# A fused perceiver, delta-attention and expert kernel: combine weights spread by DMA, cross norms on ScalarE, the first two norms of the recurrence in one factor

**Profiler page.** The page is one execution under the profiler, slowest core; times in us unless marked ns, Lnnn a source line. Parts: engine busy times, 40 slices in busy tenths (PEclk is TensorE's granted clock), DMA queues, the critical chain, the costliest instruction groups (busy, mean ns, idle before and its releaser), DMA issues.

```text
span 799.0 us, 15736 instructions
## 1 busy us (share of the span) xinstructions
PE 646.9 (81%) x6704; PEld 436.3 (55%) x6704; DVE 483.0 (60%) x1164; ACT 247.4 (31%) x543; POOL 95.1 (12%) x127
## 2 busy tenths in 40 slices
PE   2676890468789999787798699986989799999995
PEld 1433470247678877655597677775534344444442
DVE  4788654577778445557738833558567754445442
ACT  1222420475131432553443034214323122222221
POOL 2344530330000011110200001111020000000000
PEclk9777896685559999988759659966999999999998
DMA  9975013000000000000000050000000000000001
GB/s 346 310 266 193 2 43 63 0 1 2 2 2 3 3 2 1 2 1 2 1 2 2 2 169 2 1 2 1 0 1 0 0 1 8 7 13 0 1 0 27
DMA packets 13318, 29.64 MB, mean 37 GB/s; under 512 B 2272, under 2 KB 7008, under 8 KB 12992
## 3 DMA queue, kind: packets, MB, share of 16 engines
q1 hardware_dynamic: 13248, 28.64, 11.2%
HBM read 26.54 MB, written 2.10 MB: 36 GB/s over the span
## 4 chain that ended last, share of the span: by engine, by line
PE 63%; DVE 26%; ACT 3%; issue 2%; DMA 2%; POOL 2%; SPq 1%; DVEq 0%; POOLq 0%
PE psum L718 7%; PE psum L727 6%; PE psum L713 6%; PE psum L650 5%; PE psum L559 5%; PE psum L525 3%; PE psum L676 3%; PE psum L679 3%; PE psum L586 3%; PE psum L639 2%; PE psum L632 2%; PE psum L429 2%; PE psum L536 2%; PE psum L510 2%; DVE yr L1225 2%
## 5 line engine op out<-in xcount | busy, mean ns | idle before, releaser
L890 ACT ACTIVATE arena<-psum 128x512 f32<-128x512 f32 x68 | 40.5, 597 | 139.4 <-PE psum L713 124.3
L1307 DVE TENSOR_TENSOR arena<-psum,arena 128x512 f32<-128x512 f32 x64 | 44.2, 691 | 57.9 <-PE psum L718 54.7
L727 PE MATMUL psum<-arena,wed_sb 128*128 128x512 f32 x128 | 67.2, 606 | 0.0
L1311 DVE TENSOR_TENSOR arena<-psum,arena 128x512 f32<-128x512 f32 x64 | 44.3, 692 | 27.6 <-PE psum L727 27.4
L745 ACT ACTIVATE arena<-psum 128x512 f32<-128x512 f32 x56 | 33.3, 600 | 67.2 <-PE psum L525 38.5
L525 PE MATMUL psum<-arena 32*64 32x128 f32 x1024 | 42.3, 329 | 6.1 <-ACT arena L745 3.8
L910 POOL TENSOR_TENSOR rstd<-ve,neg_half 128x4 f32<-128x4 f32 x44 | 46.8, 1063 | 3.5
L909 POOL TENSOR_TENSOR ve<-ss,eps_rms 128x4 f32<-128x4 f32 x20 | 4.5, 223 | 343.1 <-ACT yr L784 249.7
L525 PEld LDWEIGHTS psum<-arena 32*64 32x64 f32 x1024 | 37.1, 166 | 12.1 <-ACT arena L745 5.3
L429 PE MATMUL psum<-ident,yn 128*128 128x128 f32 x72 | 14.9, 363 | 34.7 <-DVE yn L988 29.2
L718 PE MATMUL psum<-yT,weu_sb 128*128 128x512 f32 x68 | 36.4, 618 | 6.9 <-DVE arena L1307 6.7
(11 more groups left out here) (291 smaller groups left out, 1351.5 us busy)
## 6 DMA issues: line engine op xcount, KB each, us to landing
arena<-in_ctx_t SPq DMA_DIRECT2D x16, 514.0 KB, 6.3
arena<-in_ctx_z SPq DMA_DIRECT2D x16, 512.0 KB, 8.1
XA<-in_x SPq DMA_DIRECT2D x1, 1024.0 KB, 5.0
zlast<-in_ctx_last SPq DMA_DIRECT2D x4, 256.0 KB, 15.5
x_mid<-XA SPq DMA_DIRECT2D x2, 512.0 KB, 2.6
X<-x_mid SPq DMA_DIRECT2D x16, 64.0 KB
weg_sb<-in_we_gate SPq DMA_DIRECT2D x2, 512.0 KB, 6.3
weu_sb<-in_we_up SPq DMA_DIRECT2D x2, 512.0 KB, 6.9
```

The lines of the kernel that those rows point to most:

```text
L727: pe.matmul(x3, wed_sb[:, (p - 1) % (NPAIR + 1), :], act_a[pr], start=(p == 0), stop=False, skip_group_check=True).then_inc(x_down[pr], 1)
L890: act.activation(act_g[pr], banks[4 * pr], ACT.Silu).then_inc(x_silu[pr], 1)
L1307: dve.tensor_tensor(act_gu[pr], banks[4 * pr + 1], act_g[pr], ALU.mult).then_inc(x_gu[pr], 1)
L1311: dve.tensor_tensor(act_a[pr], banks[4 * pr + 2], act_gu[pr], ALU.mult).then_inc(x_a[pr], 1)
```

**Starting point.**

- median of three runs: 801.89 us
- profiled execution, its own time: 800.73 us
- its span in the trace: 799.0 us
- busy over the span: TensorE, VectorE, ScalarE, GpSimd: 646.9, 483.0, 247.4, 95.1 us
- mean granted TensorE clock: 0.847
- 20 to 100 us (cross block): busy TensorE, VectorE, ScalarE, GpSimd: 56.5, 63.4, 22.4, 36.0 us
- 127 to 139 us: XA out and X back: TensorE idle
- 180 to 240 us (first layer's systems): TensorE, VectorE: 48.5, 45.7 us, clock 0.50 to 0.59
- 660 to 760 us (experts, both streams): TensorE, VectorE, ScalarE: 100.0, 49.4, 22.2 us, clock 1.00

**Reference program.**

```python
def reference(x, ctx, ...):
    x = x + xattn(layernorm(x), ctx)   # causal attention; attention over 257 keys; relu MLP; a layer norm behind each
    x = x + delta(layernorm(x))        # 2 layers, T=64 steps, 8 heads of 16: rmsnorm, q/k/v/beta,
                                       #   S += beta*k (v - S k), o = S q; rmsnorm, gated MLP; final rmsnorm
    x = x + ffn(layernorm(x))          # 32 experts of width 64, 8 of them per token, and a shared one
    return x

# inside ffn, per token t and expert e (combine is zero for experts that were not chosen)
routed = einsum('tei,ehi->th', silu(h @ w_gate[e]) * (h @ w_up[e]) * combine[:, :, None], w_down)
```

**Modification.** The third term of the expert stage, the combine weights, no longer comes from a product with the 0/1 matrix: the weights go to DRAM and come back by DMA, each row broadcast to 64 partitions, two pairs of experts a time into two alternating buffers, and the gate product alternates between two PSUM banks. Two norms and the copies of the transposed weights of the cross block move from VectorE to ScalarE; the last norm is arranged as two passes. The transfers from XA to X are made per group, some of them issued by ScalarE's queue. The layer norm and the first rms norm of the recurrence become one factor. The products of dense() ahead of "lout" are taken out; those ahead of "otr" stay. XTURNS is another string of the same steps; TURNS is the same.

```diff
-XTURNS = "AABAAABAABAABBAAABAABABAABABBBABBBBBABABABBABB"
+XTURNS = "AABAABABBABAAAAAABABABABAABABBAABBBABBBABABBBB"
...
+        PER = 2
+        NSH = NPAIR // PER
+        cf = [carve(work[g])((GW,), E) for g in range(NG)]
+        shares = nc.dram_tensor("shares", (NG, 2, NPAIR * GW), F32, kind="Internal").ap()
+        share = [[stage[pr * NU + 1][:, b * PER * GW:(b + 1) * PER * GW] for b in range(2)] for pr in range(2)]
...
+        def home(g, a, s2):
+            p0 = s2 * T + a * NJ + g * GT
+            return (X[p0:p0 + GT, :].rearrange("j (t d) -> j t d", d=D),
+                    gcols(x_mid, g)[a * S + s2:(a + 1) * S:2, :].rearrange("t (j d) -> j t d", d=D))
...
-                half = slice(pr * NT * D, (pr + 1) * NT * D)
-                sp.wait_ge(x_done[pr], NU)
-                sp.dma_start(x_mid[:, half], XA[:, half]).then_inc(x_out, 16)
-                sp.wait_ge(x_out, 16 * (pr + 1))
-                for a in range(NA):
-                    for s2 in range(2):
-                        p0 = s2 * T + a * NJ + pr * NT
-                        sp.dma_start(X[p0:p0 + NT, :].rearrange("j (t d) -> j t d", d=D),
-                                     x_mid[a * S + s2:(a + 1) * S:2, half].rearrange("t (j d) -> j t d", d=D)).then_inc(x_home, 16)
+                for u in range(NU):
+                    g = pr * NU + u
+                    sp.wait_ge(x_done[pr], u + 1)
+                    sp.dma_start(gcols(x_mid, g), gcols(XA, g)).then_inc(x_out[u], 16)
+                for u in range(NU):
+                    sp.wait_ge(x_out[u], 16 * (pr + 1))
+                    for a in range(NA):
+                        for s2 in range(2 - pr):
+                            sp.dma_start(*home(pr * NU + u, a, s2)).then_inc(x_home, 16)
...
+            def load_shares(pr, k):
+                u, q = divmod(k, NSH)
+                for b in range(2):
+                    sp.dma_start(share[pr][k % 2][b * EI:(b + 1) * EI, :],
+                                 shares[pr * NU + u, b:b + 1, q * PER * GW:(q + 1) * PER * GW].partition_broadcast(EI)).then_inc(
+                                     share_in[pr][k % 2], 16)
...
+                if kind == "ec":
+                    sp.wait_ge(e_cf, (pr + 1) * NU)
+                    for u in range(NU):
+                        g = pr * NU + u
+                        for b in range(2):
+                            sp.dma_start(shares[g, b:b + 1, :].rearrange("o (p t) -> (o p) t", t=GW),
+                                         cf[g][b:E:2, :]).then_inc(e_home, 16)
+                    sp.wait_ge(e_home, 16 * 2 * NU * (pr + 1))
+                    for k in range(2):
+                        load_shares(pr, k)
+                if kind in ("x0", "x1") and l >= 0 and l % PER == PER - 1:
+                    k = int(kind[1]) * NSH + l // PER + 2
+                    if k < NU * NSH:
+                        sp.wait_ge(x_a[pr], nth(kind, l) + 1)
+                        load_shares(pr, k)
...
-                        if u == 0:
-                            dense(banks[bank + 2], 8)
...
-                        x0, x1, x2, x3 = (banks[4 * pr + k] for k in range(4))
+                        x1, x3 = banks[4 * pr + 1], banks[4 * pr + 3]
                         w = p % (NPAIR + 1)
                         if n == 0:
                             pe.wait_ge(e_cf, (pr + 1) * NU)
-                        else:
-                            pe.wait_ge(x_silu[pr], n)
+                        elif n >= 2:
+                            pe.wait_ge(x_silu[pr], n - 1)
                         if p < 0 or p % EC == 0:
                             pe.wait_ge(experts_in[w // EC], 16 * 3)
-                        pe.matmul(x0, weg_sb[:, w, :], yT[g][:, :], start=True, stop=True).then_inc(x_gate[pr], 1)
+                        pe.matmul(banks[4 * pr + 2 * (n % 2)], weg_sb[:, w, :], yT[g][:, :], start=True, stop=True).then_inc(x_gate[pr], 1)
                         if p < 1 and n > 0:
                             pe.wait_ge(x_a[pr], n)
                         elif n > 0:
                             pe.wait_ge(x_gu[pr], routed(n))
                         pe.matmul(x1, weu_sb[:, w, :], yT[g][:, :], start=True, stop=True).then_inc(x_up[pr], 1)
                         if p >= 0:
-                            if p == 0:
-                                pe.wait_ge(e_c3, g + 1)
-                                pe.wait_ge(e_mid, g + 1)
                             pe.wait_ge(x_a[pr], n)
-                            pe.matmul(x2, spread[:, p * P:(p + 1) * P], c3[g], start=True, stop=True).then_inc(x_comb[pr], 1)
...
+                if kind[0] == "c" and kind[1] != "r" and 1 <= int(kind[1:]) <= NT:
+                    m = int(kind[1:]) - 1
+                    act.wait_ge(a_tr[pr], 2 * NU + m + 1)
+                    copy(pcT[:, m, :], banks[bank + 2][:, 0:2 * P]).then_inc(at_pT[pr], 1)
+                for u in range(NU):
+                    g = pr * NU + u
+                    if kind in ("nm1", "nm2"):
+                        act.wait_ge(a_rstd[pr], int(kind[2]) * NU + u + 1)
+                        for jj in range(GT):
+                            last = act.activation(yn[g][:, jj, :], r[g][:, jj, :], ACT.Identity, bias=shift[g][:, jj:jj + 1],
+                                                  scale=rstd[g][:, jj:jj + 1])
+                        last.then_inc(a_norm[pr], 1)
...
-                    if kind == "n1":
-                        if l == 0:
-                            act.wait_ge(q_r, i + 1)
-                        else:
-                            act.wait_ge(r2_ready, i - NG + 1)
+                    if kind == "n1" and l > 0:
+                        act.wait_ge(r2_ready, i - NG + 1)
                         squares(gcols(R, g), g, q_ss)
...
-                        act.wait_ge(e_c3, g + 1)
-                        copy(c3[g][E:2 * E, :], cmid[g]).then_inc(e_mid, 1)
...
+                            pool.tensor_tensor(shift[g][:, :], mv[g][:, :, 0], minus[:, :], ALU.mult)
+                            st.after(pool.tensor_tensor(ve[g][:, :], mv[g][:, :, 1], eps_ln[:, :], ALU.add))
+                            st.after(pool.tensor_tensor(rstd[g][:, :], ve[g][:, :], neg_half[:, :], ALU.pow))
+                            pool.tensor_tensor(shift[g][:, :], shift[g][:, :], rstd[g][:, :], ALU.mult).then_inc(a_rstd[pr], 1)
...
-                        pool.wait_ge(d_var, i + 1)
+                        pool.wait_ge(q_ss, i + 1)
+                        pool.tensor_tensor(rln[g][:, :], ss[g][:, :], neg_half[:, :], ALU.pow).then_inc(q_rr, 1)
                         rsqrt(st, g, mv[g][:, :, 1], GT, eps_ln, d_rstd)
...
-                    if 1 <= n <= NT:
-                        m = n - 1
-                        dve.wait_ge(a_tr[pr], 2 * NU + m + 1)
-                        dve.tensor_copy(pcT[:, m, :],
-                                        banks[bank + 2][:, 0:2 * P]).then_inc(at_pT[pr], 1)
...
-                    elif kind in ("nm1", "nm2"):
-                        dve.wait_ge(a_rstd[pr], int(kind[2]) * NU + u + 1)
-                        normed(lambda jj: r[g][:, jj, :], lambda jj: yn[g][:, jj, :], g).then_inc(a_norm[pr], 1)
...
                     elif kind == "nm3":
+                        dve.wait_ge(a_var[pr], 3 * NU + u + 1)
+                        for jj in range(GT):
+                            last = dve.scalar_tensor_tensor(out=yn[g][:, jj, :], in0=yn[g][:, jj, :],
+                                                            scalar=mv[g][:, jj, 0:1], in1=rowv[:, G3, :],
+                                                            op0=ALU.subtract, op1=ALU.mult)
+                        done[u] = st.counted(last)
+                if kind == "nm3":
+                    for u in range(NU):
+                        g = pr * NU + u
                         dve.wait_ge(a_rstd[pr], 3 * NU + u + 1)
-                        st.after(normed(lambda jj: yn[g][:, jj, :], lambda jj: yn[g][:, jj, :], g))
-                        st.after(dve.tensor_tensor(yn[g], yn[g], bc(rowv[:, G3:G3 + 1, :], [P, GT, D]), ALU.mult))
                         dve.wait_ge(a_scaled[pr], 3 * NU + u + 1)
-                        dve.tensor_tensor(gcols(XA, g), gcols(XA, g),
-                                          yn[g].rearrange("p j c -> p (j c)"), ALU.add).then_inc(x_done[pr], 1)
+                        st.reached(done[u])
+                        for jj in range(GT):
+                            last = dve.scalar_tensor_tensor(out=tile_of(XA, g, jj), in0=yn[g][:, jj, :],
+                                                            scalar=rstd[g][:, jj:jj + 1], in1=tile_of(XA, g, jj),
+                                                            op0=ALU.mult, op1=ALU.add)
+                        last.then_inc(x_done[pr], 1)
...
+                        dve.wait_ge(d_var, i + 1)
+                        dve.tensor_scalar(ss[g][:, :], mv[g][:, :, 1], 1.0 + EPS_RMS, EPS_RMS * EPS_LN, ALU.mult,
```

(85 more changed lines are left out.)

3 lines of the change are left out of this document (1 added, 2 removed).

**Outcome.** Faster: a run takes 5.4% less time than it did.

The changed kernel takes 759.22 us (median of 4 runs, 757.88 to 759.79) against 802.49 us of the kernel before (4 runs): ratio 0.9458, 95% interval 0.944 to 0.9477.

The account below looks back on a forecast made before the run. It took TensorE to bound the expert stage and VectorE to be busiest in the cross block. Terms summed 13 + 10 + 5 + 6 + 6 - 3 = 37 us, so 765 us, range 750 to 779 us.

Parts of the forecast that it names:

- The spreading product: Expert stage: taking this f32 product out of 64 steps at 0.22 us each gives 14 us, counted as 13.
- The combine weights' way through DRAM: Expert stage: some 8 us where the casts took 3, in each stream, partly covered; 3 us slower.
- The cross block: Cross block: two norms (about 16 us, both streams) and 6.6 us of copies leave VectorE, the busiest engine; counted 10 us.
- The last norm in two passes: End of the cross block: the shorter last norm gains 1 us.
- The way from XA to X by groups: Transfer from XA to X: 6.1 us of landing stands behind a whole half's store; going by groups gains 4 us.
- The joined norms: Recurrence, both streams: dropping the squares, one GpSimd factor and one scaling gains 6 us.
- The dense products ahead of the way out of the lanes: On the chain three times, once with 3.53 us: removal gains 6 us in all, if the clock stays.

**Why the prediction was right in its time and partly wrong in its terms.**

The sum came within 6 us partly by luck: in the traces the terms that were too small and the one with the wrong sign make some 15 us, and the two that did not come make some 11 us the other way. The main causes of the measured 43 us are three: the expert stage without the product that spread the combine weights (17.9 us shorter, 13 of them the product's), the cross block, in which relieving VectorE and the new order pay only together (15.4 us, 14 of them theirs), and the joined norms (8.7 us). Put back in kernels of their own, on two other chips, the product cost 13.1 us, order and work together some 10, the norms some 7 and the dense products (runs of products whose result nobody reads) 3.1, some 33 us in all. The rest no such kernel shows; the traces have 4.4 us of it in the expert stage and 1.2 us in the last norm of the cross block. Each stretch is read from one execution of each kernel.

**The spreading product, predicted 14 us and counted as 13: right.** In the expert stage TensorE is saturated at the full granted clock for most of the time (busy 100.0 of the 100 us from 660 to 760 us in the kernel before), and each of 64 steps lost a slot of 0.22 us. With such a product put back the kernel took 773.2 us against 760.1 us without it, 13.1 us more, and the step went from 2.57 back to 2.79 us. Putting the gate product back in one bank changed 0.1 us of the stage.

**The combine weights' way through DRAM, predicted to cost 3 us more than the casts it replaced: the sign was wrong.** Its length was right: in stream A 3.8 us from the first store's issue (548.4 us) to the first load's issue (552.2 us), and 3.9 us for a load to land, some 8 us in all. But the shared expert's step and the first gate and up products need no weights, and VectorE reaches the first product with them at 557.75 us without a wait for a transfer. The prediction called it partly covered; it was all covered, and no refill was late either: VectorE's list of waits in this stage names no transfer. The casts were mis-read as well: their 3 us are one group's (2.9 us in the trace), a stream has two in a row, 6.6 us. They had held TensorE for 0.54 us in stream A and for 1.04 and 1.63 us in stream B (columns: start us, us, what; in brackets the wait), and all three gaps are gone:

```profile
637.32 1.12 PE L713 MATMUL psum<-w_sb,weg_sb 128*128 128x512 f32 x2 [1.04 <-ACT pcT L745]
...
640.93 1.13 PE L713 MATMUL psum<-yT,weg_sb 128*128 128x512 f32 x2 [1.63 <-ACT arena L890]
```

The second row waits for a silu that stood behind the last cast on ScalarE. What the stage gained beyond the product is 17.9 - 13.5 = 4.4 us; these gaps are 3.2 us of it, the rest is not traced to a cause.

**The cross block, predicted 10 us: too small, and the step that said why was incomplete.** The prediction took the gain from VectorE's relief and did not weigh the new string XTURNS, the order of the two streams' steps. With the old order put back alone the kernel lost 12.2 us; with the norms and copies on VectorE the same order is worth 2.2 us (769.9 against 767.7 us). By the first store of stream B in the traces, which ends the block: 124.9 us with neither, 124.1 us with only the work moved, 123.2 us with only the new order, 110.7 us with both. The new order brings A's MLP forward, its first half between the products of B's attention, and that asks VectorE for A's norms and B's row maxima in the same stretch; with the new order and all the work VectorE was busy 80% of the block (69% in the changed kernel). With VectorE relieved and the old order both MLPs stand at the end, one behind the other, and VectorE waits for them. That this is the way in which the two depend on each other is a reading of the traces; that they depend on each other is measured. The relief itself was under-read too: the two norms took 9.5 us of VectorE in each stream, 19 us and not 16. A part of it is more than the moved instructions' own length: a norm of 128x128 takes 0.34 us on VectorE as a rule and up to 1.4 us while GpSimd works on its 512-column products. The Trainium skill, "SBUF — State Buffer", section "SBUF: two separate sides", says of the pair of ports that VectorE and GpSimd share that whichever starts first (of VectorE, an operation in a two-port mode or with two inputs in SBUF) holds it for the whole instruction while the other waits; these 1.4 us beside GpSimd products of 1.27 us agree with it. On ScalarE each takes 0.48 us, whatever GpSimd does. The last norm in two passes, predicted 1 us, brought 1.2 us: with order and work both put back, the last sum on VectorE ends at 125.9 us, before the change at 127.1 us.

**The way from XA to X by groups, predicted 4 us: it brought nothing.** From the last sum on VectorE to the first use of X it took 11.4 us before and 11.6 us after. The step failed on its premise that a group's store could start ahead of the other's. In stream B both groups finish within 1.1 us, so there is next to nothing to overlap; and twice as many transfers of half the size, half of them issued from ScalarE's queue, land no sooner: 6.14 us on the chain before, 5.99 us after. The Trainium skill, "DMA: Bandwidth & Descriptors", section "Issuing engines are not separate DMA queues", says that a second issuing engine saves only the issuing time. The trace agrees: 8 issues in 3.1 us on each of two queues. One thing more went against it: from B's first store to the issue of B's loads it took 3.8 us, behind stream A's 16 transfers that were issued until 110.05 us. With the old order, where A's were issued until 117.9 us and B's first store came at 124.1 us, it took 2.4 us and the whole way 10.3 us. That A's transfers are the reason is likely, not shown.

**The joined norms, predicted 6 us: the mechanism was right, the size too small.** The traces differ by 8.7 us; with the two norms of the recurrence apart again alone the stretch grew by 9.6 us and the kernel took 766.1 us, some 7 us more (2.8 us came back in the stretch behind). The prediction added up the removed instructions. What it left out is order on ScalarE: the squares of stream B stood there behind A's last silu, and with a second factor and a scaling behind them B's projections began 27.8 us after the first use of X, against 18.8 us with the norms joined.

**The dense products ahead of the way out of the lanes, predicted 6 us "if the clock stays as it was": the condition failed.** These runs of eight bf16 products of 512 columns, whose result nobody reads, stood on the chain with 1.83, 1.73 and 3.53 us, and the stretch with all their places is as long without them (300.2 us) as before (299.8 us). Behind the places where they were, the granted clock is lower: 0.66 over 396 to 406 us, where it had been 1.00, so that 64 small products took 3.7 instead of 2.0 us; 0.53 instead of 0.62 over the second layer's outputs, 13.5 instead of 11.5 us. Full clock is 2.4 GHz and the low level 1.2 GHz; ahead of the second place TensorE was busy for only 2.6 of the 10.6 us from 412.3 to 422.9 us, while VectorE inverted. With the products put back alone the clock was 1.00 and 0.63 again at the two places, and the times 2.0 and 11.5 us. The Trainium skill, "TensorE: Matmul & The Clock Gate", section "What's actually happening", says that the clock is throttled by default and that activity releases it. By that rule the products bought clock for the time they took, and these traces agree. The trade is not the same in each kernel: two of the seven kernels without these products took 297 us for the stretch, 3 us less. With them put back the kernel took 763.2 us, 3.1 us more than 760.1 us, and the traces do not show these 3.1 us at their places; that part is not explained.

**What to carry to other kernels.**

Where one engine is saturated at a steady clock, the slot of a removed instruction times its count is the gain, here to within a microsecond. Where a block is a web of short waits, an order of work and a balance of work over the engines are one choice: try a new order with each new balance, since either may look worthless alone (1.7 us and 0.8 us here by the end of the block, 14 us together). Splitting a transfer brought nothing where its parts were ready within 1.1 us of each other, and a term that holds "if the clock stays as it was" has to be priced at both levels of the clock. A gain of a few microseconds can't be read from medians taken on two chips: those of the unchanged kernel were 802.5, 801.1 and 791.1 us on three.

**What the runs showed of the hardware that was not expected.**

A 128x128 f32 activation on ScalarE with scale and bias read per partition took 477 to 494 ns; one that squares with a constant scale and sums takes 300 ns in the same traces, and the readout of its sum another 190 ns, which overlaps with its neighbours. A copy of 512 columns out of PSUM takes 601 ns with a constant scale and 698 ns with one read per partition.

The stage's 64 transfers from DRAM, each row read once for each of 64 partitions (256 KB, 4 KB per partition), landed 3.3 to 5.8 us after issue, with two streams of work running, and none was waited for.
